# Rounds of 25 edge tiles with two tiles copied as columns, and the gathered rows added by VectorE in two layers

### Which function is being tuned?

```python
# layers 0 and 1 (edge_attr: 32 wide)
msg = x[src] @ W_msg + edge_attr @ W_edge
agg = segment_max(msg, dst)
x_next = leaky_relu(agg + x @ W_root + b)
# layer 2 (edge_attr: 17 wide)
w = relu(edge_attr @ W1.T + b1) @ W2.T + b2
agg = segment_sum(w * x[src], dst)
out = relu(x @ Ws.T + bs + agg @ Wn.T + bn)
```

### What was edited?

A round has 25 tiles in 5 batches instead of 15 in 3, and a layer has 129 rounds instead of 215. The fifth tile of batches 2 and 4 of a round is copied as columns instead of gathered, so 23 of 25 tiles are gathered. ScalarE copies 32 columns in each batch, VectorE 24, 24, 16, 16 and 16 in the batches of a round. In layers 0 and 1 VectorE adds the gathered rows to the edge terms, in place, and the product with the identity goes. Some tiles share memory to make room.

```diff
-RING = 3
+RING = 5
...
-MAX_REGS = 32
-ACT_COLS = [[(0, 32), (32, 64), (64, 96)], [(0, 32), (32, 60), (60, 88)], [(0, 32), (32, 60), (60, 88)]]
-DVE_COLS = [[(96, 108), (108, 120), (120, 128)], [(88, 104), (104, 116), (116, 128)],
-            [(88, 104), (104, 116), (116, 128)]]
+ACT_COLS = [[(0, 0, 32)], [(0, 32, 64)], [(0, 64, 80), (1, 0, 16)], [(1, 16, 48)], [(1, 48, 80)]]
+DVE_COLS = [[(0, 80, 104)], [(0, 104, 128)], [(1, 80, 96)], [(1, 96, 112)], [(1, 112, 128)]]
 HEAD, TAIL = 3, 2
 PAIRS = (ITERS - HEAD - TAIL) // 2
-COL_R, COL_C = RING - 1, SB - 1
-POOL_TILES = [SB - (r == COL_R) for r in range(RING)]
+HELPED, COL_C = (2, 4), SB - 1
+POOL_TILES = [SB - (r in HELPED) for r in range(RING)]
...
         state_ring = sb("state_ring", [P, RING, SB, D])
         attr_ring = sb("attr_ring", [DE0, RING, SB * P])
-        lo_hot = sb("lo_hot", [P, RING, SB, P], BF16)
-        hi_hot = sb("hi_hot", [P, RING, SB, HI], BF16)
+        hot_words = RING * SB * P // 2
+        lo_hot = dst_sb[:, 0:hot_words].bitcast(BF16).rearrange("p (r c l) -> p r c l", r=RING, l=P)
+        hi_hot = dst_sb[:, hot_words:hot_words + RING * SB * HI // 2].bitcast(BF16).rearrange(
+            "p (r c h) -> p r c h", r=RING, h=HI)
         hid_ring = sb("hid_ring", [D + 1, RING, SB * P])
-        idx_row = sb("idx_row", [1, P], I32)
-        col_rows = sb("col_rows", [D, 2, P])
+        idx_row = sb("idx_row", [1, len(HELPED), P], I32)
+        col_rows = sb("col_rows", [D, 2, len(HELPED), P])
...
         row_ring = sb("row_ring", [P, NRING, NB], I32)
-        agg = sb("agg", [P, NRING, NB, D])
+        agg = rows_ring[:, :, :, :].rearrange("p r c d -> p (r c) d")[:, 0:NRING * NB, :].rearrange(
+            "p (q c) d -> p q c d", q=NRING)
         act_t = sb("act_t", [P, NRING, NB, D])
-        feat = sb("feat", [P, NRING, NB, D])
+        feat = state_ring[:, :, :, :].rearrange("p r c d -> p (r c) d")[:, 0:NRING * NB, :].rearrange(
+            "p (q c) d -> p q c d", q=NRING)
...
         term = bank[0:RING]
-        hid_ps = bank[3:5]
+        hid_ps = bank[5:7]
         count_ps = bank[7]
         iota_ps = bank[6][:, P:2 * P]
         tail_ps, shift_ps, whole_ps, before_ps = bank[3], bank[4], bank[5], bank[6]
-        turned_ps = bank[5]
+        turned_ps = bank[7][:, 0:D]
         tr_ps = bank[0:2]
         msg_ps = bank[2:4]
...
                 sp.dma_start(attr_ring[0:width, r, :], attr[:, bass.ds(b * (SB * P), SB * P)]
                              ).then_inc(attr_loaded[r], 16)

-            def load_idx(i, begin, end, loaded):
-                lanes = src[begin:end, bass.ds(i * (RING * SB) + (COL_R * SB + COL_C), 1)]
-                with nc.allow_non_contiguous_dma("one index of each lane"):
-                    sp.dma_start(idx_row[0:1, begin:end], lanes.rearrange("p o -> o p")).then_inc(loaded, 16)
+            def load_idx(i, pieces, loaded):
+                for h, begin, end in pieces:
+                    lanes = src[begin:end, bass.ds(i * (RING * SB) + (HELPED[h] * SB + COL_C), 1)]
+                    with nc.allow_non_contiguous_dma("one index of each lane"):
...
                         pool.wait_ge(src_loaded[r], (k * ITERS + i + 1) * 16)
                         if not first:

-                            pool.wait_ge(scanned[k] if k == 2 else term_ready[k], (i - 1) * RING + r + 1)
+                            pool.wait_ge(scanned[k], (i - 1) * RING + r + 1)
                         pool.sem_inc(gather_turn, 1)
                         for c in range(POOL_TILES[r]):
...
-                def edge_terms(i, r, first):
-
-                    pe.wait_ge(attr_loaded[r], (k * ITERS + i + 1) * 16)
-                    if not first:
-
-                        pe.wait_ge(scanned[k], (i - 1) * RING + r + 1)
-                    for c in range(SB):
-                        nc.tensor.matmul(term[r][:, c * D:c * D + D], attr_ring[0:DE0, r, c * P:c * P + P],
...
-                                         (wt["w1_edge"], wt["w2_edge"])[k][:, :], start=c == 0, stop=False)
-
-                def add_rows(i, r, side):
-
-                    pe.wait_ge(gathered[k][r], (i + 1) * 16 * POOL_TILES[r])
-                    cols = POOL_TILES[r] * D
-                    last = nc.tensor.matmul(term[r][:, 0:cols], ident[:, :], flat(rows_ring[:, r, 0:POOL_TILES[r], :]),
-                                            start=False, stop=r != COL_R)
-                    if r == COL_R:
-
-                        pe.wait_ge(act_copied[k], (i + 1) * RING)
-                        pe.wait_ge(dve_copied[k], (i + 1) * RING)
-                        last = nc.tensor.matmul(term[r][:, COL_C * D:COL_C * D + D], col_rows[:, side, :],
-                                                MSG_W[k][:, :], start=False, stop=True)
-                    last.then_inc(term_ready[k], 1)
-
-                def count_nodes(i, r):
-
-                    pe.wait_ge(s_hot, i * RING + r + 1)
-                    for c in range(SB):
-                        last = nc.tensor.matmul(count_ps[0:HI, 0:P], hi_hot[:, r, c, :], lo_hot[:, r, c, :],
-                                                start=False, stop=False)
-                    last.then_inc(s_hist, 1)
...
                 def layer01(i, side, first, early, last_one):
+                    w = (wt["w1_edge"], wt["w2_edge"])[k]
                     for r in range(RING):
-                        if r + 1 < RING:
-                            edge_terms(i, r + 1, first)
-                        elif not last_one:
-                            edge_terms(i + 1, 0, False)
-                        add_rows(i, r, side)
-                        if k == 0 and r > 0:
-                            count_nodes(i, r - 1)
-                        elif k == 0 and not first:
-                            count_nodes(i - 1, RING - 1)
-                    if k == 0 and last_one:
-                        count_nodes(i, RING - 1)
+
+                        pe.wait_ge(attr_loaded[r], (k * ITERS + i + 1) * 16)
+                        if not first:
+
+                            pe.wait_ge(scanned[k] if r in HELPED else combined[k], (i - 1) * RING + r + 1)
+                        for c in range(SB):
+                            joined = r in HELPED and c == COL_C
+                            last = nc.tensor.matmul(term[r][:, c * D:c * D + D],
+                                                    attr_ring[0:DE0, r, c * P:c * P + P], w[:, :],
+                                                    start=True, stop=not joined)
+                        if r in HELPED:
+
+                            pe.wait_ge(act_copied[k], i * RING + r + 1)
+                            pe.wait_ge(dve_copied[k], (i + 1) * RING)
+                            last = nc.tensor.matmul(term[r][:, COL_C * D:COL_C * D + D],
+                                                    col_rows[:, side, HELPED.index(r), :],
+                                                    MSG_W[k][:, :], start=False, stop=True)
+                        last.then_inc(term_ready[k], 1)
+                        if k == 0:
+
+                            pe.wait_ge(s_hot, i * RING + r + 1)
+                            for c in range(SB):
+                                last = nc.tensor.matmul(count_ps[0:HI, 0:P], hi_hot[:, r, c, :],
+                                                        lo_hot[:, r, c, :], start=False, stop=False)
+                            last.then_inc(s_hist, 1)
...

                         pe.wait_ge(combined[k], (i - 1) * RING + r + 1)
-                    if r == COL_R:
-
-                        pe.wait_ge(act_copied[k], (i + 1) * RING)
+                    if r in HELPED:
+
+                        pe.wait_ge(act_copied[k], i * RING + r + 1)
                         pe.wait_ge(dve_copied[k], (i + 1) * RING)
-                        nc.tensor.transpose(turned_ps[:, 0:D], col_rows[:, side, :], ident[0:D, 0:D])
+                        h = HELPED.index(r)
+                        if not (first and h == 0):
+
+                            pe.wait_ge(cols_kept, i * len(HELPED) + h)
+                        nc.tensor.transpose(turned_ps, col_rows[:, side, h, :], ident[0:D, 0:D])
...
-                        act.wait_ge(act_idx_loaded[r], (k * ITERS + i + 1) * 16)
+                        pieces = ACT_COLS[r]
+                        act.wait_ge(act_idx_loaded[r], (k * ITERS + i + 1) * 16 * len(pieces))
                         if not early:

-                            act.wait_ge(term_ready[k], (i - 2) * RING + COL_R + 1)
+                            act.wait_ge(term_ready[k], (i - 2) * RING + HELPED[-1] + 1)
                         act.sem_inc(act_turn, 1)
-                        copy_columns(mybir.EngineType.Activation, nc.scalar.copy, side, *ACT_COLS[k][r]
-                                     ).then_inc(act_copied[k], 1)
+                        for h, begin, end in pieces:
+                            for lane, col in zip(range(begin, end),
```

(86 more changed lines are left out.)

### What does the profiler show before the change?

The page is one execution under the profiler, slowest core; times in us unless marked ns, Lnnn a source line. Parts: engine busy times, 40 slices in busy tenths (PEclk is TensorE's granted clock), DMA queues, the critical chain, the costliest instruction groups (busy, mean ns, idle before and its releaser), DMA issues.

```text
span 11892.5 us, 340627 instructions
## 1 busy us (share of the span) xinstructions
PE 9481.5 (80%) x30390; PEld 6636.1 (56%) x30390; DVE 6735.7 (57%) x36733; ACT 6456.9 (54%) x60010; POOL 8860.1 (75%) x9339
## 2 busy tenths in 40 slices
PE   7888888888888777777777777768888888888887
PEld 6666666666666655555555555545555555555556
DVE  7666666666666355555454545555555555555553
ACT  5555555555555344444444444446666666666664
POOL 5777777777777677777777777767777777777776
DMA  3333333333333333333333333323333333333333
GB/s 100 97 97 97 97 97 97 97 97 97 97 97 97 77 97 97 97 97 97 97 97 97 97 97 97 97 76 91 91 91 90 91 91 91 91 90 91 91 91 78
DMA packets 1088331, 1115.82 MB, mean 94 GB/s; under 512 B 629190, under 2 KB 876968, under 8 KB 1086434
## 3 DMA queue, kind: packets, MB, share of 16 engines
q0 software_dynamic: 298560, 459.19, 19.2%
q1 hardware_dynamic: 788018, 642.99, 17.2%
q10 hardware_dynamic: 112, 0.04, 0.0%
HBM read 606.03 MB, written 495.01 MB: 93 GB/s over the span
## 4 chain that ended last, share of the span: by engine, by line
POOL 44%; issue 29%; DMA 14%; DVE 6%; PE 3%; SPq 3%; DVEq 2%; POOLq 1%; ACT 0%; ACTq 0%
POOL rows_ring L505 42%; DMA rows_ring<-table,src_ring 9%; DMA src_ring<-in_src 4%; DVE col_rows L1050 3%; PE bank L657 2%; POOL agg L540 2%; DVE state_ring L1098 2%; SPq L409 1%; SPq L448 1%; DVEq L1098 1%; DVEq L1092 0%; DVEq L1050 0%; POOLq L274 0%; PE bank L663 0%; DVE rows_ring L1076 0%
## 5 line engine op out<-in xcount | busy, mean ns | idle before, releaser
L505 POOL DMA_INDIRECT rows_ring<-table,src_ring x9030 | 8556.6, 948 | 2888.2 <-issue 2546.1
L344 ACT COPY col_rows<-feat_all 96x1 f32 x58480 | 5703.2, 187 | 4487.1 <-issue 3642.4
L1050 DVE COPY col_rows<-feat_all 96x1 f32 x24080 | 2794.2, 145 | 2472.1 <-PE bank L657 1824.2
L657 PE MATMUL bank<-rows_ring,ident 128*128 128x480 f32 (+1 forms) x2580 | 2401.0, 1034 | 1572.7 <-DMA rows_ring<-table,src_ring 1567.1
L650 PEld LDWEIGHTS bank<-w_edge_sb,attr_ring 32*128 32x128 f32 x12900 | 2843.4, 324 | 739.9 <-issue 635.5
L650 PE MATMUL bank<-w_edge_sb,attr_ring 32*128 32x96 f32 x12900 | 3154.2, 427 | 11.9 <-DMA attr_ring<-in_ea 10.5
L1098 DVE SCALAR_TENSOR_TENSOR state_ring<-state_ring,keep,bank 128x96 f32<-128x96 f32 x6450 | 2027.4, 314 | 619.2 <-issue 51.4
L695 PE MATMUL bank<-attr_ring,w_h_sb 18*96 18x512 f32 x1290 | 1297.4, 1107 | 645.6 <-DMA attr_ring<-in_ea 638.5
L657 PEld LDWEIGHTS bank<-rows_ring,ident 128*128 128x128 f32 x2580 | 646.5, 311 | 1883.5 <-DMA rows_ring<-table,src_ring 1880.2
L713 PE MATMUL bank<-w_e_sb,hid_ring 97*128 97x96 f32 x6450 | 1556.2, 428 | 0.0
L713 PEld LDWEIGHTS bank<-w_e_sb,hid_ring 97*128 97x128 f32 x6450 | 1445.5, 332 | 119.4 <-issue 117.4
(11 more groups left out here) (108 smaller groups left out, 2163.6 us busy)
## 6 DMA issues: line engine op xcount, KB each, us to landing
running<-state_ring SPq DMA_DIRECT2D x1935, 240.0 KB
rows_ring<-table,src_ring POOLq DMA_INDIRECT x9030
attr_ring<-in_ea SPq DMA_DIRECT2D x1290, 80.0 KB
src_ring<-in_src SPq DMA_DIRECT2D x1935, 2.5 KB
attr_ring<-in_ea SPq DMA_DIRECT2D x645, 45.0 KB
idx_row<-in_src SPq DMA_DIRECT2D x1290, 0.0 KB
idx_row<-in_src SPq DMA_DIRECT2D x1075, 0.1 KB
idx_row<-in_src SPq DMA_DIRECT2D x860, 0.1 KB
```

The costliest lines, as they stand in the source:

```text
L344: last = copy(col_rows[:, side, lane:lane + 1], feat_all[0:D, bass.ds(col, 1)])
L505: pool.indirect_dma_start(rows_ring[:, r, c, :], None, table[k][:, :], bass.IndirectOffsetOnAxis(ap=src_ring[:, r, c:c + 1], axis=0),).the ...
L657: last = nc.tensor.matmul(term[r][:, 0:cols], ident[:, :], flat(rows_ring[:, r, 0:POOL_TILES[r], :]), start=False, stop=r != COL_R)
L1050: last = v.tensor_copy(col_rows[:, side, lane:lane + 1], feat_all[0:D, bass.ds(col, 1)])
```

### What were the times without the change?

| | before |
|---|---|
| median of 3 runs | 11893.91 us |
| profiled execution | 11894.18 us, its span 11892.5 us |
| PE busy | 9481.5 us (80%) |
| DVE busy | 6735.7 us (57%) |
| ACT busy | 6456.9 us (54%) |
| POOL busy | 8860.1 us (75%) |
| the chain that ended last | POOL 44%, issue 29%, DMA 14%, DVE 6%, PE 3% |
| gathers of the edge phases (L505) | 9030, mean 948 ns |
| stretch 300 to 3500 us (layer 0) | POOL 2419.50 us, 2560 instructions; DVE 2162.34 us |
| stretch 4100 to 7300 us (layer 1) | POOL 2419.45 us, 2559 instructions; DVE 1603.22 us |
| stretch 8300 to 11300 us (layer 2) | POOL 2270.78 us, 2392 instructions; ACT 1940.04 us |

### What was expected?

GpSimd's gathers were taken to bound the kernel, with VectorE level with them in layer 0. Gains of 54 us (layer 1), 20 us (layer 2) and part of layer 0's made about 90 us: 11800 us, range 11725 to 12020 us.

### What happened to the run time?

Slower: a run takes 8.5% more time than it did.

The kernel took 12902.61 us, the median of 4 runs (12885.24 to 12904.58), against 11893.85 us before: a ratio of 1.0845, 95% interval 1.0826 to 1.0864. It is 1009 us slower; 11800 us was forecast. The profiled execution took 12885.24 us, its span is 12883.3 us.

The account below looks back on a forecast made before the run.

Parts of the forecast that it names:

- Gathers set the pace of the kernel before: GpSimd, all layers: 1.25 us a gather; 43 of 3010 fewer per layer, 129 in all, save 161 us, ending about 11733 us.
- VectorE needs 28.6 us in layer 0: VectorE, layer 0: 28.6 us a round, level with GpSimd's 28.8 us, error 1.5 us either way; layer 0 gains nothing.
- Layer 1 gains its 54 us: Layer 1: without one-hots, it gains its whole 54 us from the fewer gathers.
- layer 2 is a matter of ScalarE: Layer 2: ScalarE's five batches take 28.4 us, small waits push it past 28.8 us; 20 of 54 us gained.
- ScalarE has just enough time: ScalarE, layers 0 and 1: 0.172 us a column, 27.6 us a round, just enough; layer 2: 28.4 us plus small waits.
- The identity product is off the path: TensorE: the identity product is off GpSimd's path, so removing it is worth nothing itself.
- The way to end slower: VectorE, layer 0: register loads not hidden, 31.5 us a round, 348 us added, about 12080 us; any slowdown over 0.2%: chance 0.26.

### Why was the prediction wrong?

**The main cause.** VectorE, not GpSimd, sets the pace of all three layers after the change: a round of 25 tiles takes 33.0, 30.6 and 32.1 us, where 23 gathers need 28.8 us. The reason is the 96 columns of a round that VectorE copies by index (53 to 67 for as many tiles before): its sequencer must load their indices into registers and issue copies addressed by them. With its copies taken from fixed columns and no indices loaded, and all else as changed, the kernel took 11782.72 us beside 11883.2 us for the kernel before (one run each); with one wide copy instead, 0.9912 of the kernel before, where the changed kernel takes 1.0845. How much is the loads and how much the copies' issue no run parts; in one batch the rows show 1.1 and 0.75 us.

**Gathers set the pace of the kernel before, and 129 fewer of them are worth 161 us, an end at 11733 us, if nothing else comes to bind.** The path was right, the 161 us was more than came: with VectorE's columns copied as one, the kernel gained 104 us (11768.64 us beside 11872.53 us). Its layers 0 and 1 ran at 28.8 us a round; layer 2, at 29.2 us, gained little.

**VectorE needs 28.6 us in layer 0, 5.2 us for a batch of 16 columns and 6.5 us for one of 24.** This is the step that failed first. Away from the loop's turn, batches took 5.3 to 6.0 us and 7.0 to 7.5 us. The forecast priced the copies and put the loads of their indices at nothing. The loads hid only under what was queued ahead of them: one of 24 indices held the sequencer for about 1.9 us and left 1.0 us of idle time in layer 0, and 1.7 us in layer 1. With copies from fixed columns and no loads, the batch of 24 took 5.17 us, so registers cost 1.9 us in it. The copies themselves were priced too high, 0.12 us each, where 20 queued ones took 1.88 us; by luck that hid part of the miss. The Trainium skill, page "DMA: Bandwidth & Descriptors", section "Latency and other measured facts", gives a `tensor_load` a floor of about 600 ns; the trace agrees, with 594 ns as the shortest load in the stretch of before (8 or 12 indices), and in layer 1 of the changed kernel it shows 1.1 us for 16 and up to 2.0 us for 24.

**No term for the turn of the loop.** VectorE pauses 3.0 us once in two rounds, 1.5 us a round. Before, the same turn showed 0.30 us, so there was no row for it to be priced from. With four rounds in a pass the kernel took 1.0687 of the kernel before and not 1.0845, about 190 us less.

**Layer 1 gains its 54 us, and layer 2 is a matter of ScalarE.** Here VectorE was not costed at all, since it had no one-hots. It has the same 96 columns, and lost 1.4 us a round in layer 1 and 2.9 us in layer 2 against the kernel before. For layer 2 only ScalarE was looked at.

**ScalarE has just enough time, and in layer 2 a little too little.** Behind VectorE this hardly showed: ScalarE's copies were 3% of the chain in layer 2 of the changed kernel. With VectorE's wide copy, rounds of 28.8, 28.8 and 29.2 us held ScalarE's 160 columns, and in layer 2 the chain went through ScalarE. With VectorE's single copies from fixed columns, layer 2 too ran at 28.8 us, with ScalarE's work the same; why the two differ stays open.

**The identity product is off the path, and its going is worth nothing.** Right for the kernel before: with the addition moved to VectorE alone it took 11890.25 us against 11872.53 us, 0.15% more. In the changed kernel, the addition put back on TensorE gave about 210 us of the 1009 us back: the addition runs while copies are issued behind it, and the batch of 24 took 7.12 us without it and 7.04 us with it.

**The way to end slower.** The forecast named it: register loads that don't hide, 31.5 us a round in layer 0, 12080 us. The loads are part of the cause that the runs showed; this rival was given to one layer of three, and its round was 1.5 us short, as much as the share of the pause.

Summed by the rounds, which took 29.2 us before: (33.0 - 29.2) + (30.6 - 29.2) + (32.1 - 29.2) = 8.1 us, times 129 rounds is 1045 us, an estimate from the steady stretches; 1009 us were measured.

### What carries over to other kernels?

Before work is given to an engine with slack, count the time of its sequencer too, not its busy share alone: VectorE was 57% busy before and 70% after, and it is the bottleneck. An instruction whose address comes from a register brings the load of that register with it, and here this load hid only behind work already queued. Do the sum for every stage that the work goes to, and make it for a whole loop pass with its turn.

### What did the runs show of the hardware that was not expected?

- Twenty single copies behind an addition take 1.29 us from the start of the first with fixed addresses, and 1.88 us with addresses from registers.
- The turn of VectorE's loop took 0.30 us before and 0.31 us with one wide copy, and 3.0 us with the changed kernel's single copies, with index loads or without. So it is not the loads, and it goes with the number of instructions in the pass. With those for registers, branches and waits, VectorE's pass has 271 to 289 of them before, 207 to 254 with the wide copy, 389 to 436 with fixed columns and 591 to 638 after. It does not grow on from there: with passes of 1177 to 1272 instructions the sequencer stood 3.0 to 3.2 us at the turn in all layers. The queue that brings instructions goes the same way: 1621 packets before, 1423 with the wide copy, 2675 after, 2353 with fixed columns. The Trainium skill, page "Advanced Engine Details and Errata", section "ISA Cache", states a cache of two lines of 256 instructions each. That the pause is the refilling of it fits these counts, but no run here shows it alone.
- In the run with the addition back on TensorE, the granted clock fell from 1.00 to 0.50 (1.2 of 2.4 GHz) at the end of layer 0 and stayed there, with TensorE busy 156.13 of 200 us just before and 157.66 just after:

```profile
3900.00:4100.00 200.00, 156.13 (x553) 109.55 (x552) 152.49 (x816) 96.14 (x984) 132.82 (x142) 1.00 0.34 88
4100.00:4300.00 200.00, 154.57 (x568) 114.26 (x567) 136.82 (x663) 79.28 (x773) 130.41 (x137) 0.90 0.33 83
4300.00:4500.00 200.00, 157.66 (x583) 135.03 (x582) 79.97 (x427) 66.30 (x482) 136.34 (x139) 0.50 0.30 77
```

The trace gives the edge-term products a mean of 427 ns in layer 0 at 1.00 and in layer 1 at 0.50 alike, and there TensorE waited 17.8 of 100 us for VectorE. No cost of the lower clock can be read from this run. Nor is one seen in the kernel before on the same chip: six of its 13 runs had a mean granted clock of 0.663 and took 11872.16 to 11874.61 us, the seven at 1.00 took 11870.75 to 11874.51 us.
